# Identity matmuls in four idle places of TensorE, and the last placement of weights split over two engines

## The chip, the cores and the metric

The kernel runs on all 8 cores of one Trainium2 chip, as two dies of four cores (0 to 3 and 4 to 7). No core talks to another: each computes a quarter or an eighth of the work by itself. The metric is the device time of the slowest core in microseconds. Five engines work side by side on a core and wait for one another through semaphores: PE (TensorE; its weight loads are shown as PEld), DVE (VectorE), ACT (ScalarE), POOL (GpSimd) and SP (SyncE, which here only issues DMAs). Everything is float32, so one matmul of the program stands as two matmul records in the trace, and one transpose as one.

## The reference, cut to what matters

The input x has 4 sequences of 256 tokens of width 256. Three layers follow, each as `x = layernorm(x + layer(x))`.

1. A gated linear attention with 16 heads of width 128. Queries, keys, values and a slot weight w are projections of x followed by a causal convolution over 4 tokens and a SiLU; a decay g is a log-sigmoid of a low-rank projection, and beta a sigmoid. Two states are carried over the 256 tokens:

```python
Sk = Sk * gt[:, :, None, :] + k_t[..., :, None] * bw[:, :, None, :]
Sv = Sv * gt[..., None] + bw[..., None] * v_t[:, :, None, :]
s = jnp.einsum('bhd,bhdm->bhm', q_t, Sk) * SCALE
a = jax.nn.softmax(s, axis=-1)
o_t = jnp.einsum('bhm,bhmd->bhd', a, Sv)
```

The output is normed per head, gated, and projected by Wo.

2. A mixture of four experts of width 256 that are slices of a context; each token goes to the expert that its token id names: `silu(x W) * (x W)`, times W again.

3. A mixture of six experts of width 176. The mean of the tokens of a sequence is multiplied with a gate matrix, a softmax of it picks two experts, and both are applied to every token of the sequence with a GELU between.

## The kernel before, in words

Two cores share a sequence: both compute the attention and the first mixture for all its 256 tokens, and in the last layer each takes its half of the tokens. The 16 heads are worked through in G = 4 groups of 4 heads; a tile then has 128 partitions and N = 4 x 256 = 1024 columns, in two halves of HC = 512, or in NBLK = 8 blocks of 128.

The recurrence is not run token by token. It is split into 8 levels: level l joins neighbouring runs of 2^(l-1) tokens, and products of decays (`lev`, filled by POOL and ACT) connect them. All engines run programs written out by hand, in a fixed order, and each names the semaphore counts that it waits for. No planner is involved.

**Start.** SP issues the loads: `x_t` first, then the projection weights of w, then the rest (L508 and after). PE waits for a tile of ones from DVE (semaphore `one`), runs `keep_warm(9, ones_f, J[1])`, that is 9 matmuls of the ones with themselves that nobody reads, and then, when `x_t` and the first weights have landed, `pe_piece(pe, 0, 0)` (L583): the first piece of the first group's projections. ACT multiplies a piece's result with one convolution tap (L987) and DVE adds the three others (L1244). Twelve such pieces make up a group; the pieces of group h + 1 are woven into the levels of group h.

**A group.** The body of each engine runs the 8 levels, then the softmax over the slots: PE transposes the logits, DVE takes maxima, ACT does the exponentials (L1157), PE transposes back (L808), and DVE (L1401) and ACT (L1160) copy the two halves of the probabilities to `a_t`. Then the level weights: for each of the 8 levels, in the order `weight_order(h)`, the probabilities times the decays (`ap_t`) are made either by POOL (L1670) or, for the places k in `vector_places(h)`, by DVE (`scaled_probs`, L1358, one instruction for each half), and PE multiplies them with the keys' weights (`near_tiles`, L822; L854 and L858 for levels 7 and 8). DVE selects the near ones into `ws_t` (L1415, L1424), ACT copies (L1178) them into the block-diagonal tile `wd_t`, once for partitions 0 to 63 and once for 64 to 127 (semaphore `wps`). PE waits for `vcs`, `wps`, `w7s` and `wxs`, and multiplies `wd_t` (L873) and `wx_t` (L876) with the values: the group's outputs, into the banks MP[0] and MP[1]. ACT squares them (L1193), DVE sums the squares (L1451), ACT and DVE make the norm and DVE applies it (L1462), PE transposes (L896), DVE applies the gate (L1488), and PE multiplies with Wo (`wo_product`, `last_wo_product`, L690).

In the first three groups PE has projection pieces of the next group to do in the waits. In the last group there is no next group, and the order of the levels differs (`W_ORDER_LAST`).

**After the groups.** DVE adds the residual and norms (L1526, L1499, L1506, L1508, L1511; POOL makes the inverse root, L1687). PE meanwhile runs `keep_warm(12, out=TP[0])`: 12 identity matmuls (L609). Then transposes (L909), `expert_in` (L921) and `expert_out` (L930) of the four experts; DVE adds and norms again (L1517 to L1511); PE sums the tokens with matmuls of one column (L951), transposes this core's half (L909) and makes the gate logits (L960, six columns); DVE picks the experts in some ten small steps, while PE multiplies with W1 in 9 chunks (L970) into six banks, which ACT frees with the GELU (L1229) and DVE weights (L1588). Then come 9 pairs of matmuls with W2 (L977), the last norm, and the store.

What the change touches: `keep_warm` is

```python
def keep_warm(count, src=ident, out=TP[1]):
    for _ in range(count):
        nc.tensor.matmul(out[:, 0:P], src, src, start=True, stop=True)
```

Of the kernel before, what the change touches and what calls it, by code (L numbers as in the profile page):

```python
# [27 lines left out]
ACT = mybir.ActivationFunctionType  # L28
# [3 lines left out]
P = 128  # L32
# [6 lines left out]
G = H // NS  # L39
# [3 lines left out]
NBLK = N // P  # L43
# [8 lines left out]
TS = 64  # L52
# [13 lines left out]
AP_VECTOR = (1, 3, 5)  # L66
# [3 lines left out]
def vector_places(h):  # L70
    return AP_VECTOR_LAST if h == G - 1 else AP_VECTOR
# [10 lines left out]
def weight_order(h):  # L82
    return W_ORDER_LAST if h == G - 1 else W_ORDER
# [4 lines left out]
def turn_order(h):  # L88
    return (0, 1) if h == G - 1 else HALF_ORDER
# [68 lines left out]
def build(nc, a):  # L158
# [3 lines left out]
    def sbuf(name, cols, dt=F32):  # L162
        t = nc.sbuf_tensor(name, [P, cols], dt)
        tensors.append(t)
        return t.__enter__()

    def psum(name):
        t = nc.psum_tensor(name, [P, 512], F32)
        tensors.append(t)
        return t.__enter__()  # L170

    def sem(name):
        t = nc.semaphore(name)
        tensors.append(t)
        return t.__enter__()
# [19 lines left out]
    wd_t = sbuf("wd_t", N)  # L195
    ws_t = sbuf("ws_t", NBLK * TS)
# [11 lines left out]
    ones_f = sbuf("ones_f", P)  # L208
# [7 lines left out]
    J = [psum("j0"), psum("j1")]  # L216
    TP = [psum("t0"), psum("t1")]
# [59 lines left out]
    def p_right(par, l):  # L277
        if l == LEVELS:
            return p8.rearrange("p (n h) -> p n h", h=P)
        return halves(p_of(par, l), 1 << (l - 1))[:, :, 1, :]  # L280

    def right(t, l):
        return halves(t, 1 << (l - 1))[:, :, 1, :]
# [25 lines left out]
    def compact(t, l):  # L309
        return t.rearrange("p (n h) -> p n h", h=1 << (l - 1))  # L310
# [62 lines left out]
    w_d = sem("level_weights")  # L373
    wsl = sem("near_weights_selected")
    wps = sem("near_weights_placed")
    w7s = sem("level_seven_placed")
    wxs = sem("cross_weights_copied")
    o_d = sem("outputs")
# [180 lines left out]
    def pe_piece(pe, h, i, bank=None):  # L559
        which, half = i // 2, i % 2  # L560
        pe.wait_ge(d_w[which], 16 * (h + 1))
        if bank is not None:
            pe.wait_ge(e_f1s, 2)
        elif i < 2:
            if h > 0:
                pe.wait_ge(cvt, 3 * HP * (CONV_PIECES * h - 1 + i))
            if i == 1 and h > 2:
                pe.wait_ge(wo_a, h - 2)
        elif i < 6 or h == 0:
            pe.wait_ge(cvt, 3 * HP * (CONV_PIECES * h + i - 1))  # L570
        elif i < CONV_PIECES:
            pe.wait_ge(sgd, 4 * h + i - 3)
        elif i < CONV_PIECES + 2:
            pe.wait_ge(cvt, 3 * HP * (CONV_PIECES * h + i - 3))
        else:
            pe.wait_ge(sgd, 4 * h + i - CONV_PIECES - 1)
        for j in range(HP):
            s = half * HP + j
            out = (bank or J[i % 2])[:, j * T:(j + 1) * T]
            if which <= T_V:  # L580
                for c in range(DC):
                    o = which * KIND_COLS + (c * NS + s) * P
                    mm = nc.tensor.matmul(out, wts[:, o:o + P], x_t[:, c * T:(c + 1) * T],  # L583
                                          start=(c == 0), stop=(c == DC - 1))
            else:
                o, src = (W_F2, f1_t) if which == T_G else (W_G2, g1_t)
                mm = nc.tensor.matmul(out, wts[:, o + s * P:o + (s + 1) * P], src[:, :], start=True, stop=True)  # L587
        mm.then_inc(proj, 1)
# [16 lines left out]
    def _(pe):  # L605

        def keep_warm(count, src=ident, out=TP[1]):
            for _ in range(count):
                nc.tensor.matmul(out[:, 0:P], src, src, start=True, stop=True)  # L609

        pe.wait_ge(one, 1)
        keep_warm(9, ones_f[:, :], J[1])
        pe.wait_ge(d_x, 16)
        pe_piece(pe, 0, 0)

# [23 lines left out]
        def w_norms(h):  # L639
            pe.wait_ge(w2s, h + 1)  # L640
            if h > 0:
                pe.wait_ge(wsl, 7 * h)
            for half, bank in enumerate(norm_banks(h)):
                cols = slice(half * HC, (half + 1) * HC)
                mm = sum_slots(bank[:, :], w2_t[:, cols])
            mm.then_inc(ssq, 1)
# [58 lines left out]
        def body(h, par, n, last, ahead):  # L705
# [126 lines left out]
            for k, l in enumerate(weight_order(h), 1):  # L832
# [14 lines left out]
                out = WB[k]  # L847
# [15 lines left out]
            if not last:  # L863
                w_norms(h + 1)

            pe.wait_ge(vcs, 2 * h + 2)
            pe.wait_ge(wps, 2 * (h + 1))
            pe.wait_ge(w7s, h + 1)
            pe.wait_ge(wxs, h + 1)

            for i in range(NBLK):
                out = MP[i // 4][:, i % 4 * P:(i % 4 + 1) * P]
                mm = nc.tensor.matmul(out, wd_t[:, i * P:(i + 1) * P], vc_t[:, i * P:(i + 1) * P],  # L873
                                      start=True, stop=(i % 2 == 0))
                if i % 2:
                    mm = nc.tensor.matmul(out, wx_t[:, i // 2 * P:(i // 2 + 1) * P], vc_t[:, (i - 1) * P:i * P],  # L876
                                          start=False, stop=True)
                if i % 4 == 3:
                    mm.then_inc(o_d, 1)
# [9 lines left out]
            elif ahead:  # L889
                pe_piece(pe, h + 2, 0)  # L890


            for n, half in enumerate(turn_order(h)):
                pe.wait_ge(ons, 2 * h + n + 1)
# [3 lines left out]
                mm.then_inc(ont, 1)  # L898

        heads(pe, body)  # L900

        pe.wait_ge(wxs, G)
# [23 lines left out]
        def expert_out(e):  # L926
            pe.wait_ge(xhs, e + 1)
            for i in range(TB):
                for ef in range(e * DC, (e + 1) * DC):
                    mm = nc.tensor.matmul(MP[i][:, 0:D], h_sb[:, ef * T + i * P:ef * T + (i + 1) * P],  # L930
                                          ctx_sb[:, ef * F_X:(ef + 1) * F_X],
                                          start=(ef == 0), stop=(ef == E_X * DC - 1))
                if e == E_X - 1:
                    mm.then_inc(y_d, 1)
# [8 lines left out]
            expert_out(e - 2)  # L943
        expert_out(E_X - 2)
        expert_out(E_X - 1)

        pe.wait_ge(ln_x, 2 * TB)
        for c in range(DC):
# [82 lines left out]
    def _(act):  # L1031
# [43 lines left out]
        def body(h, par, n, last, ahead):  # L1075
# [95 lines left out]
            tiles = lambda x, w: x.rearrange("p (i t) -> p i t", t=w)  # L1171
# [3 lines left out]
            act.wait_ge(wsl, 7 * h + 7)  # L1175
            for q in range(P // TS):
                rows = slice(q * TS, (q + 1) * TS)
                nc.scalar.activation(tiles(wd_t[rows, :], P)[:, :, q * TS:(q + 1) * TS],  # L1178
                                     tiles(ws_t[rows, :], TS), ACT.Copy).then_inc(wps, 1)
            if not last:  # L1180
                act.wait_ge(w_d, 9 * h + 8)
                nc.scalar.activation(wd_t[0:P // 2, :].rearrange("p (i t) -> p i t", t=P)[:, :, P // 2:P],
# [67 lines left out]
    def _(dve):  # L1250
# [17 lines left out]
        def qk1_product(h, par):  # L1268
            nc.vector.tensor_tensor(compact(qk1_t, 1), right(pt(par, T_Q), 1), left(pt(par, T_K), 1),
                                    ALU.mult).then_inc(qks, 1)  # L1270
# [35 lines left out]
        def body(h, par, n, last, ahead):  # L1306
# [44 lines left out]
            def scaled_probs(k, half):  # L1351
                l = weight_order(h)[k - 1]
                u = 1 << (l - 1)
                n = HALF // (2 * u)
                o = k % APS * HALF + half * HALF // 2
                if k > APS:
                    dve.wait_ge(w_d, 9 * h + k - APS + 1)
                ap = nc.vector.tensor_tensor(compact(ap_t[:, o:o + HALF // 2], l), right(MP[half][:, :], l),  # L1358
                                             p_right(par, l)[:, half * n:(half + 1) * n, :], ALU.mult)
                if half:  # L1360
                    ap.then_inc(apv, 1)
# [37 lines left out]
                wo_add(h - 1, SP_[1])  # L1399
            dve.wait_ge(at_d, 2 * h + 1)  # L1400
            nc.vector.tensor_copy(a_t[:, 0:HC], MP[0][:, :]).then_inc(ats[0], 1)  # L1401
            for k in AP_VECTOR:
                scaled_probs(k, 0)
            dve.wait_ge(ats[1], h + 1)
            for k in AP_VECTOR:
                scaled_probs(k, 1)
            for k in vector_places(h)[len(AP_VECTOR):]:
                scaled_probs(k, 0)
                scaled_probs(k, 1)

# [3 lines left out]
            tiles = lambda x, w: x.rearrange("p (i t) -> p i t", t=w)  # L1414
# [17 lines left out]
            if not last:  # L1432
                dve_taps(dve, h + 1, nxt, 2 * T_V + 1)
                qk_product(h + 1, nxt)
                qk1_product(h + 1, nxt)
            if last:
                dve.wait_ge(d_tail[0], 16)
                nc.vector.tensor_scalar(eid[:, :], tok, float(TID_PER_EXPERT), None, ALU.is_ge).then_inc(ge1, 1)
                for e in range(2, E_X):
                    dve.wait_ge(ge1, e - 1)  # L1440
                    nc.vector.scalar_tensor_tensor(eid[:, :], tok, float(e * TID_PER_EXPERT), eid[:, :],
                                                   ALU.is_ge, ALU.add).then_inc(ge1, 1)
# [49 lines left out]
            if not is_first(h) and h < G - 2:  # L1492
                wo_add(h - 1, J[1])

        heads(dve, body)


# [31 lines left out]
        blocks = lambda t: [t[:, i * D:(i + 1) * D] for i in range(TB)]  # L1529
# [244 lines left out]
```

## Time and profile before

| | |
|---|---|
| runs shown | 297.33, 298.6 and 319.46 us, median 298.6 us |
| the profiled execution | 299.0 us; span of its slowest core (core 5) 297.2 us, so 1.8 us lie around the span |
| spans of its eight cores | 290.9 us (core 6) to 297.2 us (core 5) |
| busy on core 5 | PE 274.5 us (92%), DVE 220.9 us (74%), ACT 199.4 us (67%), POOL 138.9 us (47%) |

Unless another core is named, every row and every moment is of core 5, in us from the start of its span. A busy PE may be slow: the granted clock (PEclk) is 1.00 where the engine had its full clock, 2.4 GHz, and 0.50 at the lower level, 1.2 GHz. Ends of matmuls are modelled, and a line of the timeline stands for as many instructions as its count says. In the first microseconds, before the clock first changes, the record has no event, and the durations of the matmuls show the level.

### The profile page before, as it was taken

What the parts mean: (1) busy time and instruction counts of PE and PEld (TensorE: products, weight loads), DVE (VectorE), ACT (ScalarE), POOL (GpSimd) and SP (SyncE); (2) the same over time, 40 slices, a digit from 0 to 9 for tenths busy, and PEclk for the clock granted to TensorE, in tenths of its full rate; (3) what the DMA queues carried; (4) which work ended last, traced back from release to release, by engine and by line L of the source; (5) the groups of instructions that cost most, each with busy time, mean ns of one, the idle gap of its engine ahead of it and who ended that gap; (6) DMA issues with size and microseconds to landing.
All of it is one profiled execution on the core that took longest, in us unless ns stands there. A gap on an engine that the chain in (4) does not pass through costs nothing.

```text
span 297.2 us, 6766 instructions; the slowest of 8 cores (290.9 to 297.2 us)
## 1 busy us (share of the span) xinstructions
PE 274.5 (92%) x2620; PEld 232.7 (78%) x2620; DVE 220.9 (74%) x478; ACT 199.4 (67%) x355; POOL 138.9 (47%) x115
## 2 busy tenths in 40 slices
PE   5999799999999899999999999999999966999593
PEld 5787677888987689888878888986788865878492
DVE  1396698995899999768889996899978745343552
ACT  1378989858989894887988857988974544023160
POOL 0004089831896994249589731887940700000000
PEclk9999999999999999999999999999999987799869
DMA  7959752222211122220030000007800000000000
GB/s 151 312 144 227 207 186 74 71 73 71 75 49 48 49 74 73 70 73 2 3 141 2 0 3 0 4 0 233 306 8 0 4 2 0 0 1 3 0 0 18
DMA packets 6256, 20.49 MB, mean 69 GB/s; under 512 B 832, under 2 KB 1360, under 8 KB 5968
## 3 DMA queue, kind: packets, MB, share of 16 engines
q1 hardware_dynamic: 6224, 20.05, 22.3%
q8 instruction: 21, 0.34, 0.5%
q14 instruction: 11, 0.09, 0.1%
HBM read 19.90 MB, written 0.15 MB: 67 GB/s over the span
## 4 chain that ended last, share of the span: by engine, by line
PE 63%; DVE 11%; issue 8%; ACT 1%; POOL 0%; POOLq 0%; DVEq 0%
PE j L583 9%; PE s L767 8%; PE s L822 5%; PE t L822 4%; PE t L748 4%; PE j L690 4%; PE m L730 4%; PE j L587 4%; PE m L873 2%; DVE pre L1244 2%; PE m L930 2%; PE s L636 2%; PE j L598 2%; PE m L663 1%; PE j L921 1%
## 5 line engine op out<-in xcount | busy, mean ns | idle before, releaser
L1244 DVE SCALAR_TENSOR_TENSOR pre<-j,taps_t,pre 128x255 f32<-128x255 f32 (+2 forms) x192 | 77.4, 471 | 15.2 <-ACT pre L987 15.2
L583 PE MATMUL j<-x_t,wts 128*128 128x256 f32 x232 | 57.0, 390 | 5.5 <-DVE pre L1244 3.6
L583 PEld LDWEIGHTS j<-x_t,wts 128*128 128x128 f32 x232 | 43.3, 195 | 14.9 <-issue 9.9
L1649 POOL TENSOR_TENSOR s_t<-s_t,tm_t 128x512 f32<-128x512 f32 x21 | 26.9, 1280 | 21.2 <-DVE tm_t L1336 21.1
L987 ACT ACTIVATE pre<-j,taps_t 128x256 f32<-128x256 f32 x64 | 26.8, 476 | 14.1 <-PE j L583 14.1
L1670 POOL TENSOR_TENSOR ap_t<-a_t,lev 128x512 f32<-128x512 f32 x15 | 19.8, 1348 | 32.8 <-ACT a_t L1160 32.8
L767 PE MATMUL s<-am_t,rt_t 128*128 128x128 f32 x224 | 29.7, 276 | 0.5 <-DVE am_t L1317 0.3
L1687 POOL TENSOR_TENSOR sm<-sm 128x2 f32<-128x2 f32 (+1 forms) x3 | 2.0, 654 | 56.4 <-DVE sm L1508 56.4
L767 PEld LDWEIGHTS s<-am_t,rt_t 128*128 128x128 f32 x224 | 27.4, 192 | 1.1 <-DVE am_t L1317 0.5
L1115 ACT ACTIVATE rt_t<-t 128x512 f32<-128x512 f32 x28 | 16.5, 590 | 15.0 <-PE t L748 15.0
L1626 POOL TENSOR_TENSOR lev<-lev 128x512 f32<-128x512 f32 x20 | 24.6, 1228 | 0.0
L1336 DVE TENSOR_TENSOR tm_t<-s,lev 128x512 f32<-128x512 f32 x28 | 19.3, 689 | 6.9 <-PE s L767 6.4
L1618 POOL TENSOR_TENSOR lev<-lev 128x512 f32<-128x512 f32 x20 | 22.6, 1132 | 1.1 <-ACT lev L1087 1.1
L1087 ACT ACTIVATE lev<-lev 128x1024 f32<-128x1024 f32 x20 | 22.5, 1123 | 0.0
L1601 POOL TENSOR_TENSOR pre<-pre,beta_b 128x1024 f32<-128x1024 f32 x4 | 9.5, 2364 | 24.0 <-DMA beta_b<-beta_scratch 23.6
L730 PEld LDWEIGHTS m<-pre,ap_t 128*64 128x64 f32 x384 | 13.1, 137 | 7.3 <-issue 5.1
L1123 ACT ACTIVATE a_t<-lev 128x512 f32<-128x512 f32 x24 | 15.3, 639 | 4.1 <-POOL lev L1626 2.8
L1038 ACT ACTIVATE ap_t<-pre 128x512 f32<-128x512 f32 x24 | 15.1, 631 | 2.6 <-PE m L730 2.6
L748 PE MATMUL t<-cst,a_t 128*128 128x128 f32 x96 | 15.6, 285 | 1.2 <-DVE og_t L1488 1.2
L730 PE MATMUL m<-pre,ap_t 128*64 128x64 f32 x384 | 16.5, 228 | 0.0
L1317 DVE TENSOR_TENSOR am_t<-m,cst 128x512 f32<-128x512 f32 x24 | 16.3, 681 | 0.0
L992 ACT ACTIVATE pre<-pre 128x1024 f32<-128x1024 f32 x16 | 16.2, 1055 | 0.1
(217 smaller groups left out, 598.7 us busy)
## 6 DMA issues: line engine op xcount, KB each, us to landing
wts<-in_w_proj SPq DMA_DIRECT2D x16, 512.0 KB, 5.0
wts<-in_w_mix SPq DMA_DIRECT2D x1, 2259.0 KB, 10.8
wts<-in_w_low SPq DMA_DIRECT2D x8, 256.0 KB, 4.3
beta_b<-beta_scratch SPq DMA_DIRECT2D x4, 512.0 KB, 5.2
wo_t<-in_w_o SPq DMA_DIRECT2D x4, 512.0 KB, 7.8
pre<-in_w_ctx SPq DMA_DIRECT2D x1, 1024.0 KB, 8.8
cst<-in_consts SPq DMA_DIRECT2D x1, 608.0 KB, 10.5
lev<-in_w_setup SPq DMA_DIRECT2D x1, 272.0 KB, 6.5
```

What stands on the lines that cost most here:

```text
L583: mm = nc.tensor.matmul(out, wts[:, o:o + P], x_t[:, c * T:(c + 1) * T], start=(c == 0), stop=(c == DC - 1))
L730: mm = nc.tensor.matmul(out[q * PT:(q + 1) * PT, b * PT:(b + 1) * PT], left_tile(kl_t, b, q, l), right_tile(queries, b, q, l), start=True, ...
L748: mm = nc.tensor.transpose(out[:, b * P:(b + 1) * P], src, ident)
L767: mm = nc.tensor.matmul(out[:, b * P:(b + 1) * P], buf(rt_t, l)[:, b * P:(b + 1) * P], buf(am_t, l)[:, b * P:(b + 1) * P], start=True, sto ...
L822: mm = nc.tensor.matmul(bank[q * TS:(q + 1) * TS, i * width:(i + 1) * width], stationary[:, n * TS:(n + 1) * TS], moving[:, n * width:(n + ...
L987: nc.scalar.activation(pt(par, which)[:, s * T:(s + 1) * T], J[i % 2][:, j * T:(j + 1) * T], ACT.Copy, scale=tap_col(h, s, which, TAPS - 1 ...
L1087: nc.scalar.activation(kept_pair(l, u), kept_pair(l - 1, u), ACT.Copy).then_inc(kpt, 1)
L1244: nc.vector.scalar_tensor_tensor(y[:, n:T], J[i % 2][:, j * T:(j + 1) * T - n], tap_col(h, s, which, TAPS - 1 - n), y[:, n:T], ALU.mult, A ...
L1618: nc.gpsimd.tensor_tensor(halves(p_of(par, l), u)[:, :, 1, :], hp[:, :, 1, :], hp[:, :, 0, u - 1:u].to_broadcast([P, N // (2 * u), u]), AL ...
L1626: nc.gpsimd.tensor_tensor(halves(q_of(par, l), u)[:, :, 0, :], halves(qv, u)[:, :, 0, :], hp[:, :, 1, u - 1:u].to_broadcast([P, N // (2 * ...
L1649: nc.gpsimd.tensor_tensor(dst, dst, src, ALU.add).then_inc(sas, 1)
L1670: nc.gpsimd.tensor_tensor(compact(ap_t[:, k % APS * HALF:(k % APS + 1) * HALF], l), right(a_t[:, :], l), p_right(par, l), ALU.mult).then_i ...
```

## The change

Four calls of `keep_warm` are new or longer. At the start 16 matmuls of ones stand where 9 stood. In the last group, 5 identity matmuls stand between the level weights and the waits for the placed weights, and 8 between the outputs and the transposes of the normed outputs. After the experts, 12 stand ahead of the wait for the normed rows. All are put into PE's fixed order without a wait of their own.

The last group's placement of `ws_t` into `wd_t` is divided otherwise. Before, ACT did partitions 0 to 63 for all 8 blocks, then 64 to 127 for all blocks. Now ACT does partitions 0 to 63, blocks 0 to 3 and then blocks 4 to 7, and DVE does partitions 64 to 127 in the same two steps, with a semaphore of its own (`wpv`). PE waits for the first step of both before block 0, and for the second step before block 4. On DVE the two copies stand ahead of the four instructions that make the expert ids, of `numerators(1)` and of the sum's square.

In all groups, DVE's order of the `scaled_probs` differs: it was first halves of places 1, 3 and 5, the wait for ACT's half of the probabilities, second halves of 1, 3 and 5, then (last group) place 7; it is first halves of 1 and 3, the wait, second halves of 1 and 3, then place 5 (and 7) with both halves.

```diff
         pe.wait_ge(one, 1)
-        keep_warm(9, ones_f[:, :], J[1])
+        keep_warm(16, ones_f[:, :], J[1])
         pe.wait_ge(d_x, 16)
         pe_piece(pe, 0, 0)
...
+            if last:
+                keep_warm(5, out=J[0])
+
             pe.wait_ge(vcs, 2 * h + 2)
-            pe.wait_ge(wps, 2 * (h + 1))
+            if last:
+                pe.wait_ge(wps, 2 * h + 1)
+                pe.wait_ge(wpv, 1)
+            else:
+                pe.wait_ge(wps, 2 * (h + 1))
             pe.wait_ge(w7s, h + 1)
             pe.wait_ge(wxs, h + 1)
 
             for i in range(NBLK):
+                if last and i == NBLK // 2:
+                    pe.wait_ge(wps, 2 * h + 2)
+                    pe.wait_ge(wpv, 2)
...
+            if last:
+                keep_warm(8, out=J[0])
+
             for n, half in enumerate(turn_order(h)):
                 pe.wait_ge(ons, 2 * h + n + 1)
...
         expert_out(E_X - 2)
         expert_out(E_X - 1)
+        keep_warm(12, out=TP[1])
 
         pe.wait_ge(ln_x, 2 * TB)
...
             for q in range(P // TS):
                 rows = slice(q * TS, (q + 1) * TS)
-                nc.scalar.activation(tiles(wd_t[rows, :], P)[:, :, q * TS:(q + 1) * TS],
-                                     tiles(ws_t[rows, :], TS), ACT.Copy).then_inc(wps, 1)
+                if last:
+                    blocks = slice(q * NBLK // 2, (q + 1) * NBLK // 2)
+                    nc.scalar.activation(tiles(wd_t[0:TS, :], P)[:, blocks, 0:TS], tiles(ws_t[0:TS, :], TS)[:, blocks, :],
+                                         ACT.Copy).then_inc(wps, 1)
+                else:
+                    nc.scalar.activation(tiles(wd_t[rows, :], P)[:, :, q * TS:(q + 1) * TS],
+                                         tiles(ws_t[rows, :], TS), ACT.Copy).then_inc(wps, 1)
...
-            for k in AP_VECTOR:
-                scaled_probs(k, 0)
+            scaled_probs(AP_VECTOR[0], 0)
+            scaled_probs(AP_VECTOR[1], 0)
             dve.wait_ge(ats[1], h + 1)
-            for k in AP_VECTOR:
-                scaled_probs(k, 1)
-            for k in vector_places(h)[len(AP_VECTOR):]:
+            scaled_probs(AP_VECTOR[0], 1)
+            scaled_probs(AP_VECTOR[1], 1)
+            for k in vector_places(h)[2:]:
                 scaled_probs(k, 0)
                 scaled_probs(k, 1)
...
             if last:
+                dve.wait_ge(wsl, 7 * G)
+                for n in range(2):
+                    blocks = slice(n * NBLK // 2, (n + 1) * NBLK // 2)
+                    nc.vector.tensor_copy(tiles(wd_t[TS:P, :], P)[:, blocks, TS:P],
+                                          tiles(ws_t[TS:P, :], TS)[:, blocks, :]).then_inc(wpv, 1)
                 dve.wait_ge(d_tail[0], 16)
```

## Rows read from the trace of the kernel before

**Rows 1.** Spans of the cores: span, mean granted TensorE clock.

```profile
core 5: 297.2 us, clock 0.971
core 6: 290.9 us, clock 0.981
```

**Rows 2.** The page's chain of work that ended last, by engine.

```profile
PE 63%; DVE 11%; issue 8%; ACT 1%; POOL 0%; POOLq 0%; DVEq 0%
```

**Rows 3.** Busy by stretch: length, PE, PEld, DVE, ACT, POOL (counts), PEclk, DMA share, GB/s.

```profile
241.00:243.26 2.26, 0.01 (x1) 0.03 (x1) 2.07 (x5) 1.34 (x3) 0.00 (x0) 0.85 0.00 0
243.26:248.72 5.46, 5.46 (x24) 5.17 (x24) 1.23 (x4) 1.80 (x2) 0.00 (x0) 0.50 0.01 3
...
281.35:288.30 6.95, 6.95 (x37) 6.65 (x37) 4.50 (x22) 4.35 (x10) 0.00 (x0) 0.60 0.00 0
```

**Rows 4.** Timeline, start on core 5: start, length, engine, line, tiles, count, [idle before].

```profile
1.05 4.21 PE L609 MATMUL j<-ones_f 128*128 128x128 f32 x18 [1.05 <-DVE ones_f L1251]
7.22 3.57 PE L583 MATMUL j<-x_t,wts 128*128 128x256 f32 x8 [1.96 <-DMA wts<-in_w_proj]
11.86 2.43 DVE L1244 SCALAR_TENSOR_TENSOR pre<-j,taps_t,pre 128x255 f32<-128x255 f32 x6 [9.78 <-ACT pre L987]
```

**Rows 5.** Timeline, start on core 4 (two rows), then core 6 (two rows).

```profile
6.48 1.97 PE L583 MATMUL j<-x_t,wts 128*128 128x256 f32 x8 [1.30 <-DMA wts<-in_w_proj]
9.51 2.43 DVE L1244 SCALAR_TENSOR_TENSOR pre<-j,taps_t,pre 128x255 f32<-128x255 f32 x6 [7.43 <-ACT pre L987]
...
5.36 2.66 PE L583 MATMUL j<-x_t,wts 128*128 128x256 f32 x8
9.08 2.43 DVE L1244 SCALAR_TENSOR_TENSOR pre<-j,taps_t,pre 128x255 f32<-128x255 f32 x6 [7.00 <-ACT pre L987]
```

**Rows 6.** Timeline, last group on core 6.

```profile
236.77 1.10 PE L822 MATMUL s<-ap_t,bw_t 128*64 128x32 f32 x32
240.12 0.68 PE L873 MATMUL m<-vc_t,wd_t 128*128 128x128 f32 x4 [2.25 <-issue]
...
242.65 0.39 PE L876 MATMUL m<-vc_t,wx_t 128*128 128x128 f32 x2
...
246.91 4.78 PE L690 MATMUL j<-wo_t,og_t 128*128 128x256 f32 x16
```

**Rows 7.** Timeline, last group on core 5.

```profile
231.91 1.12 PE L822 MATMUL s<-ap_t,lev 128*64 128x32 f32 x32 [0.17 <-DVE ap_t L1358]
...
239.90 1.10 PE L822 MATMUL s<-ap_t,bw_t 128*64 128x32 f32 x32
241.88 1.28 ACT L1178 ACTIVATE wd_t<-ws_t 64x512 f32<-64x512 f32 x2 [3.16 <-DVE ws_t L1424]
243.26 1.19 PE L873 MATMUL m<-vc_t,wd_t 128*128 128x128 f32 x4 [2.26 <-issue]
250.93 1.25 PE L896 MATMUL s<-cst,am_t 128*128 128x128 f32 x8 [2.21 <-DVE am_t L1462]
252.52 5.38 PE L690 MATMUL j<-wo_t,og_t 128*128 128x256 f32 x16 [0.34 <-DVE og_t L1488]
257.14 0.42 DVE L1526 TENSOR_TENSOR res_t<-j,res_t 128x256 f32<-128x256 f32 x1 [4.11 <-PE j L690]
257.73 2.84 PE L609 MATMUL t<-cst 128*128 128x128 f32 x24
```

**Rows 8.** Timeline, third group on core 5: the product with Wo.

```profile
144.55 3.62 PE L690 MATMUL j<-wo_t,og_t 128*128 128x256 f32 x16
```

**Rows 9.** Timeline, behind the experts on core 5.

```profile
278.56 0.42 ACT L1221 ACTIVATE pre<-pre 128x256 f32<-128x256 f32 x1 [5.85 <-DVE pre L1511]
278.90 1.05 PE L951 MATMUL s<-cst,pre 128*128 128x1 f32 x8 [2.94 <-DVE pre L1511]
280.47 1.02 PE L960 MATMUL m<-wts,rt_t 128*128 128x6 f32 x4 [0.24 <-DVE rt_t L1557]
288.32 4.35 PE L977 MATMUL s<-wts,lev 128*128 128x256 f32 x18
```

More of the change, by code:

```diff
@@ L375, in build @@
     wps = sem("near_weights_placed")
+    wpv = sem("lower_near_weights_placed")
     w7s = sem("level_seven_placed")
```

## The prediction

> **What bounds the kernel now.** I read the spans of the cores first. The slowest core took 297.2 us and the fastest 290.9 us [rows 1], although all eight run the same program on equal amounts of work. So some of the time is not the program's own. The chain of work that ended last comes next: PE holds 63% of it, DVE 11% [rows 2]. The question is then at what rate PE works. The table by stretches says it: behind a standstill from 241.00 to 243.26 the granted clock is at the lower level, 0.50, for the whole of the last group's outputs, and it is 0.60 on average in the products with W1 [rows 3]. At the start the durations show the level: on core 5 eight matmuls of the first piece take 3.57 us, on core 4 the same eight take 1.97 us [rows 4, 5]. In the outputs core 6 is the counter-example: with the same wait ahead of them (2.25 against 2.26 us) its clock held, and they ran from 240.12 to 243.04, 2.92 us, where core 5 needed 5.46 us [rows 3, 6]. So a standstill of this length brings the fall on some cores and not on others. The kernel is bound by PE's chain, and in three places by a PE at half its clock.
>
> **The price of an identity matmul.** It stands as two records of 128 columns. The call of 12 that is already there behind the product with Wo took 2.84 us for 24 records, 0.118 us each [rows 7]. At the low level the 18 records at the start took 4.21 us, 0.234 us each [rows 4].
>
> **Start, 16 for 9.** The 9 end at 5.26; PE then stands for 1.96 us until the first weights land, and the first piece runs slowly [rows 4]. 32 records at the low price end at 1.05 + 7.49 = 8.54; if the clock rises on the way, the second part costs half, and they end a little behind the landing at 7.22. I take 7.4, because on core 4 the clock was up when the first piece came, behind 9 matmuls only [rows 5]. At the full clock DVE's first add follows 3.03 us after the first piece's start [rows 5], so at 10.4 instead of 11.86: -1.4. The ends are -1.6 (start at 7.22) and +1.3 (all low: 8.54 + 4.64 = 13.2, the 4.64 being core 5's own distance in [rows 4]). Does it come through to the end? Core 6's first add is 2.78 us earlier than core 5's, and its last product of level weights starts 3.13 us earlier [rows 4 to 7]. So all of it does.
>
> **Order of the scaled probabilities.** In the last group PE stood 0.17 us for place 1 [rows 7]. That product is now ready one half-tile sooner, so -0.2; between 0 and four times that, if each group had such a gap.
>
> **The placement and the 5.** ACT's two copies of 512 columns took 1.28 us and PE began 0.10 us behind them [rows 7]. Now PE waits for a copy of 256 columns on each of two engines. The nearest row is ACT's copy of 256 columns, 0.42 us [rows 9], so PE starts at 241.88 + 0.42 + 0.10 = 242.40 instead of 243.26: -0.9. The ends are -1.0 (a half costs 0.32) and 0 (two engines on one tile hinder each other). The second step comes 0.42 us after the first and is wanted 12 records, some 1.4 us, later: nothing. The 5 identity matmuls are 10 records, 1.18 us from 241.00, and end at 242.18 behind the waits' cover; at the low price they would end at 243.34, 0.9 too late. On DVE the two copies push the expert ids, the second sums of numerators and their square back by some 0.84 us. They are wanted by the norm, which waits for the second half's outputs, 12 records behind the first; I count nothing, at worst 0.8.
>
> **The clock in the outputs.** 24 records that took 5.46 us [rows 3] go at core 6's 2.92 us [rows 6]: -2.5, since PE now stands only some 0.2 us ahead of them; 0 if the clock falls all the same.
>
> **The 8.** 16 records, 1.89 us, lie in the wait of 2.21 us for the normed outputs [rows 7]: nothing; at the low price 3.74 us, so 1.5 too late.
>
> **The product with Wo.** DVE's add came 4.62 us after its start, with 12 of the 16 records behind it [rows 7]. In the third group 16 took 3.62 us [rows 8], so 12 take 2.7: -1.8, between 0 and -1.9.
>
> **The 12 behind the experts.** They are as many as the call that took 2.84 us [rows 7] and lie in a wait of 2.94 us [rows 9], which a 0.1 us margin covers; at the low price 5.6 us, 2.7 too late.
>
> **The products with W1.** 9 chunks, 36 records, fill 281.35 to 288.30 at a mean clock of 0.60 [rows 3]. At 0.118 us they take 4.25 us, -2.7; the gate logits ahead of them would go from 1.02 [rows 9] to some 0.5 us, so -3.2 if the clock holds, 0 if it falls as before. Here cover is thin: from the end of the 12 until 281.35 [rows 3] PE has matmuls of one and of six columns, two transposes and two waits [rows 9]. That is 2.7 us of little work instead of 6.2 us of little or none. I take half, -1.6, as a low stretch that is shorter or falls on fewer records.
>
> **Sum:** -1.4 - 0.2 - 0.9 - 2.5 - 1.8 - 1.6 = -8.4 us on core 5. From the profiled execution's 299.0 us that gives **290.6 us**. The median of the runs shown is 0.4 us lower, 298.6, so this is -2.7%. The other cores should come out near it: core 6, which had the start and the outputs for nothing, is at 290.9 + 1.8 = 292.7 us and still gets the order, the placement and the tail's half, 2.7 us, plus part of the Wo term, and loses about 1 us where its first piece now waits behind the 16. What is left between the cores is the landing of the first weights (before 5.36 to 7.22 us in [rows 4, 5]).
>
> **Rivals.** (a) The tail holds its clock wholly: 290.6 - 1.6 = 289.0. For it speaks that the standstill is filled, against it the one-column matmuls. (b) The clock falls again in the normalisation: between the 8 and the product with Wo PE has only 8 transposes and two waits, 2.3 us in all. The Wo term is lost: 292.4. Core 6 speaks for it: its clock was up in the outputs, and yet its product with Wo took 4.78 us [rows 6] against the 3.62 us of [rows 8]; against it, core 6 had the whole wait there without an instruction. The Trainium skill, page "TensorE: Matmul & The Clock Gate", Part 4 (PE-mode transpose), says that transposes do not count as a busy PE in the way that matmuls do; by that rule this case gets likelier, 292.4 instead of 290.6, and no row here shows a stretch of transposes alone that could settle it. (c) The tail gets nothing: the clock falls in the thin stretch, later than before, and the low time moves on to the same products: 292.2. (d) The change does not do what it says: identity matmuls do not hold the clock in the last group or the tail. Then 2.5, 1.8 and 1.6 are lost: 296.5. Against it: the call of 12 behind the product with Wo. (e) Slower: the identity matmuls meet a low clock and stand ahead of real work. The price is 1.3 at the start, 1.5 for the 8, 2.7 for the 12; the placement gains nothing since the 5 end at 243.34; the order gives 0.2. 299.0 + 5.3 = 304.3. It decides where a call's records cost more than its cover: above 2.21 / 16 = 0.138 us for the 8, 2.94 / 24 = 0.122 us for the 12. Against it: the mean of 0.85 over the standstill from 241.00 means that the clock was up when it began [rows 3], and the eight records at 278.90 took 0.13 us each [rows 9], near the full price.
>
> **How the numbers follow.** The forecast has 0.45, (a) 0.15, (b) 0.15, (c) 0.11, (d) 0.10, (e) 0.04. A measurement of this kernel tells about 2% from no change, so faster means under 292.6 and slower above 304.6. The forecast but for a tenth of it, all of (a), and half of (b) and (c), which lie 0.2 and 0.4 below the bound, make 0.41 + 0.15 + 0.13 = 0.69, and I say 0.70 for faster. (d), the rest of these, and half of (e) make 0.27 for within 2%. 0.03 is left for slower. The range goes from 288.0, (a) with the start's and the placement's better ends and some more, to 294.5, where (b) and (c) come together, 294.0, and a little beyond; it leaves out (d) and (e), 0.14, and the extremes below.
>
> **What would show it.** In the profile of the changed kernel: the first piece at about 2 us for its eight records on every core, and DVE's first add near 10.4. L873 starting some 1.4 us behind the last L822 instead of 2.26, and the 24 records of the outputs in about 2.9 us on all cores with PEclk 1.00. L690 in 3.6 us; if it is 4.5 or more with PEclk below 1, (b). L970 in 4.3 to 5.5 us; 7 us means (c). The waits before L896 and L951 still end on DVE; if one ends on L609's own records instead, (e) is at work there. The prediction is wrong as a whole if the cores still differ by 6 us, which would mean that the clock was not what set them apart, or if the start's gain does not reach the last group.

## The result, and the profile after

The changed kernel took 290.81 us in the median, the kernel before 298.82 us beside it: a ratio of 0.9743, with a 95% interval of [0.9708, 0.9779]. It is faster, and the forecast was 290.6 us. Some executions of a kernel fall into a slower state, in which one die has a lower clock; the ratios leave them out, and the medians without them are 298.60 us before, 293.31 us in e1_start9, 296.17 us in e4_waits_only, 292.28 us in e11_split_load and 293.11 us in e12_split_and_fill. The sum behind the forecast holds less well than the total, as the table below shows.

First the spans of the cores and the page's chain of work that ended last, after.

```profile
core 3: 287.7 us, clock 0.994
...
core 7: 288.2 us, clock 0.999
...
PE 64%; DVE 9%; issue 6%; ACT 3%; POOL 0%; POOLq 0%; DVEq 0%
```

The eight cores lie between 286.8 and 288.2 us; before, 6.3 us separated the two of [rows 1]. PE still holds the chain [rows 2], and it now holds it at its full clock.

The timeline of core 7, the slowest after (start, length, engine, line, tiles, count, [idle before]):

```profile
1.05 5.26 PE L610 MATMUL j<-ones_f 128*128 128x128 f32 x32 [1.05 <-DVE ones_f L1271]
7.50 1.97 PE L584 MATMUL j<-x_t,wts 128*128 128x256 f32 x8 [1.19 <-DMA wts<-in_w_proj]
10.53 2.42 DVE L1264 SCALAR_TENSOR_TENSOR pre<-j,taps_t,pre 128x255 f32<-128x255 f32 x6 [8.45 <-ACT pre L1002]
...
239.91 1.38 PE L610 MATMUL j<-cst 128*128 128x128 f32 x10
240.86 0.72 ACT L1195 ACTIVATE wd_t<-ws_t 64x256 f32<-64x256 f32 x2 [3.16 <-DVE ws_t L1444]
240.86 0.49 DVE L1460 COPY wd_t<-ws_t 64x256 f32<-64x256 f32 x2
241.38 0.68 PE L884 MATMUL m<-vc_t,wd_t 128*128 128x128 f32 x4
...
244.13 1.95 PE L610 MATMUL j<-cst 128*128 128x128 f32 x16
246.50 1.26 PE L910 MATMUL s<-cst,am_t 128*128 128x128 f32 x8 [0.42 <-DVE am_t L1487]
248.09 3.69 PE L691 MATMUL j<-wo_t,og_t 128*128 128x256 f32 x16 [0.33 <-DVE og_t L1513]
...
269.69 2.84 PE L610 MATMUL t<-cst 128*128 128x128 f32 x24
272.80 1.05 PE L966 MATMUL s<-cst,pre 128*128 128x1 f32 x8 [0.27 <-DVE pre L1536]
279.28 4.35 PE L992 MATMUL s<-wts,lev 128*128 128x256 f32 x18
```

The first piece takes 1.97 us where core 5 took 3.57 [rows 4]. The 16 matmuls of ones are done at 6.31, ahead of the weights, and PE still stands for 1.19 us. In the last group the standstills of 2.26 and 2.21 us [rows 3, 7] are filled with records of L610, and what is left of the second is 0.42 us. The product with Wo takes 3.69 us instead of 5.38 [rows 7].

The same core by stretches (length, PE, PEld, DVE, ACT, POOL with counts, PEclk, DMA share, GB/s): placement, outputs, transposes and product with Wo, and the tail from the one-column matmuls to the product with W2.

```profile
239.98:241.38 1.40, 1.32 (x12) 1.16 (x11) 1.22 (x3) 0.52 (x2) 0.00 (x0) 1.00 0.00 0
241.38:244.30 2.92, 2.92 (x26) 2.92 (x27) 2.59 (x6) 2.09 (x3) 0.00 (x0) 1.00 0.03 6
246.50:251.03 4.53, 4.20 (x22) 3.47 (x23) 1.96 (x4) 1.12 (x1) 0.00 (x0) 1.00 0.00 0
272.80:279.28 6.48, 6.24 (x50) 5.62 (x50) 4.68 (x22) 4.10 (x12) 0.00 (x0) 1.00 0.00 0
```

PEclk reads 1.00 in all four, where [rows 3] had 0.50 in the outputs and 0.60 in the products with W1.

Put end to end, the slowest core of before (5) and of after (7) differ as follows. The columns are lengths in us; the forecast's terms stand beside them.

| stretch | before | after | difference | forecast |
|---|---|---|---|---|
| to DVE's first add | 11.86 | 10.53 | -1.33 | -1.4 |
| to the end of the last level weights | 229.14 | 229.45 | +0.31 | -0.2 |
| to the first output | 2.26 | 1.40 | -0.86 | -0.9 |
| the outputs | 5.46 | 2.92 | -2.54 | -2.5 |
| to the product with Wo | 3.80 | 3.79 | -0.01 | 0 |
| the product with Wo | 5.38 | 3.69 | -1.69 | -1.8 |
| to the one-column matmuls | 21.00 | 21.02 | +0.02 | 0 |
| to the product with W2 | 9.42 | 6.48 | -2.94 | -1.6 |
| to the end | 8.88 | 8.92 | +0.04 | 0 |

The span lost 9.0 us, 0.6 more than the 8.4 forecast, but the time lost only 8.2: the profiled execution of after lies 2.6 us above its span, that of before 1.8. So the nearness of 290.6 to 290.81 is partly luck.

### The profile page after: what moved, and what is told of

Its sections match the earlier page's. It is cut to its first block, busy times and chain, and to the rows that moved or that the text cites. A ratio compares the mean times of both kernels' runs of the same rounds, so it can differ in the third digit from the quotient of the medians.

```text
span 288.2 us, 6897 instructions; the slowest of 8 cores (286.8 to 288.2 us)
## 1 busy us (share of the span) xinstructions
PE 272.6 (95%) x2684; PEld 232.0 (80%) x2684; DVE 221.1 (77%) x480; ACT 198.3 (69%) x355; POOL 137.9 (48%) x115
## 4 chain that ended last, share of the span: by engine, by line
PE 64%; DVE 9%; issue 6%; ACT 3%; POOL 0%; POOLq 0%; DVEq 0%
PE j L584 10%; PE s L768 8%; PE s L823 5%; PE t L823 5%; PE t L749 4%; PE m L731 4%; PE j L588 4%; PE j L691 3%; PE m L944 2%; PE s L637 2%; PE m L884 2%; PE j L599 2%; DVE pre L1264 1%; PE m L664 1%; PE j L935 1%
## 5 line engine op out<-in xcount | busy, mean ns | idle before, releaser
L584 PE MATMUL j<-x_t,wts 128*128 128x256 f32 x232 | 55.4, 382 | 4.8 <-DVE pre L1264 3.6
L584 PEld LDWEIGHTS j<-x_t,wts 128*128 128x128 f32 x232 | 42.3, 190 | 13.7 <-issue 9.1
```

## The experiments

The theory was the forecast's: what the change gives is mostly PE's clock, held by the identity matmuls in each standstill, and a smaller part is the shorter placement; each place acts by itself. The rivals were that the waits alone do it (the placement shortens the standstill enough), that the start's gain is swallowed later, and that transposes would not hold the clock. A second run of the changed kernel itself (e9_after_again) bounds the scatter. All other kernels are edits of the changed one.

### e1_start9: the start back at 9

```diff
-        keep_warm(16, ones_f[:, :], J[1])
+        keep_warm(9, ones_f[:, :], J[1])
```

> The changed kernel with 9 matmuls of ones at the start, as before, and all else of the change. Theory A (the clock sets the cores apart, and what the start loses comes through to the end): on some cores the first piece takes 2.4 to 3.7 us again instead of 1.97, DVE's first add on the worst core comes at 11.5 to 12.1 us instead of 10.5, and the slowest core's time is 1.0 to 1.6 us above the changed kernel's 290.8: about 292.1. Theory B (the start is hidden behind loads or DVE work later): the first add is late all the same, but the time stays at 290.8 +- 0.4.

Measured: 293.45 us, ratio 0.9804 [0.9776, 0.9832]. The timeline of its slowest core, 2, at the start:

```profile
8.04 3.75 PE L584 MATMUL j<-x_t,wts 128*128 128x256 f32 x8 [3.36 <-DMA wts<-in_w_proj]
```

The first piece is slow again behind a standstill of 3.36 us, DVE's first add comes at 12.86, 2.33 us later than on core 7 of after, and the last level weights end at 242.00, 2.0 us later than after's 239.98. Over the eight cores the first add comes at 11.38 on the average (10.25 in after), 1.14 us later, and the level weights end 1.09 us later. So the delay reaches the last group whole: the start counts. The 2.5 us between the times (293.31 and 290.81) exceed the 1.0 to 1.6 expected: three of its cores, the slowest among them, also lost the clock in the tail, which on core 2 makes 7.97 us from the one-column matmuls to W2 instead of 6.48.

### e2_no5_8 and e4_waits_only: without the 5 and the 8, and without any of the four

```diff
-            if last:
-                keep_warm(5, out=J[0])
...
-            if last:
-                keep_warm(8, out=J[0])
```

> The changed kernel without the 5 and the 8 identity matmuls of the last group; placement and order stay. Theory A (these matmuls hold the clock): PE stands 1.4 us ahead of the outputs and 2.2 us behind them, the clock falls in one or both on nearly every core, the outputs take 2.9 to 5.5 us, the product with Wo 4.3 to 5.4 us instead of 3.69: 1.7 to 4.2 us more, about 293.5. Theory B (the shorter wait for the placement is what helps, and 1.4 us of standstill no longer costs the clock): outputs 2.9 us, Wo 3.7 us on all cores, 290.8 +- 0.4.

e4_waits_only also goes back to 9 at the start and takes out the 12; only the placement and the order stay.

> No new identity matmul at all (9 at the start, none in the last group or behind the experts); the placement on two engines and the new order of the scaled probabilities stay. Theory A: only the shorter waits are left, 0.9 and 0.2 to 0.3 us, with the low clock as in the kernel before, about 297.5; three single losses (1.3, 2.7 and 2.2) on top of 290.8 would give 297.0. Theory B (the waits are the gain): 290.8 to 292.

Measured: e2_no5_8 292.96 us, 0.9825 [0.978, 0.987]; e4_waits_only 296.26 us, 0.991 [0.9888, 0.9932]. The timelines of the last group, core 1 of e2_no5_8 first, then core 0 of e4_waits_only:

```profile
240.49 0.68 PE L881 MATMUL m<-vc_t,wd_t 128*128 128x128 f32 x4 [1.42 <-ACT wd_t L1189]
245.61 1.57 PE L904 MATMUL s<-cst,am_t 128*128 128x128 f32 x8 [2.21 <-DVE am_t L1481]
247.20 4.98 PE L691 MATMUL j<-wo_t,og_t 128*128 128x256 f32 x16
```

```profile
239.20 0.68 PE L881 MATMUL m<-vc_t,wd_t 128*128 128x128 f32 x4 [1.39 <-ACT wd_t L1188]
246.34 4.41 PE L691 MATMUL j<-wo_t,og_t 128*128 128x256 f32 x16
```

Two things are to be seen. The product with Wo loses its clock where the 8 are missing: 4.26 to 4.98 us on 5 of 8 cores of e2_no5_8, 4.36 to 5.0 on all 8 of e4_waits_only, 3.69 on all 8 of after. On that core 1 the stretch with 0.50 is 246.41:249.82, and it begins 0.8 us behind the end of the wait of 2.21 us, when PE is at work again. The outputs, however, mostly keep the full clock without the 5: the first four records take 0.68 us (1.19 in [rows 7]) behind a standstill of 1.4 us. They took 2.92 us on 12 of the 16 cores of these two kernels. So the shorter placement alone does most of what the forecast gave to the 5. And e4_waits_only, which keeps this, gained only 2.5 us of 7.8. No run leaves out the 8 alone; but on 9 of the 13 cores that lost the clock in the product with Wo the outputs had held it, so there the fall goes with the wait that the 8 fill.

### e5_old_place and e10_old_place_again: the old placement with the 5 in front

Both restore the old placement (ACT does both partition halves over all blocks, PE waits for both) and keep all identity matmuls. The second is the first again, as its size was a surprise.

```diff
-            if last:
-                pe.wait_ge(wps, 2 * h + 1)
-                pe.wait_ge(wpv, 1)
-            else:
-                pe.wait_ge(wps, 2 * (h + 1))
+            pe.wait_ge(wps, 2 * (h + 1))
```

> The changed kernel with the last placement as before: ACT alone, first partitions 0 to 63 of all blocks, then 64 to 127. Theory A (the wait for the placement lies on the path, the clock is held by the identity matmuls): L873's counterpart starts 2.26 us behind the last level weights instead of 1.40, the clock holds all the same because the 5 fill 1.4 us of it, so +0.9 us: about 291.7. Rival: with 0.9 us more of standstill the clock falls in the outputs on some cores, +1.6 to 2.5 more: 293 to 294. Theory B (the placement is not on the path): 290.8 +- 0.3.

> The changed kernel with the old placement once more, since its first timing, about 293.0 between 292.85 and 293.3 for most executions, is 2.2 us above the changed kernel where the rows show 0.86 us on every core. If 0.86 us is all, 291.7; if the longer standstill costs something more in most executions, 293 again, and the rows of the slowest core should show where.

Measured: 293.26 us, 0.982 [0.9786, 0.9853], and 293.21 us, 0.982 [0.9788, 0.9851]. The timeline of e5_old_place, core 0:

```profile
239.15 1.28 ACT L1186 ACTIVATE wd_t<-ws_t 64x512 f32<-64x512 f32 x2 [3.17 <-DVE ws_t L1432]
240.53 0.68 PE L877 MATMUL m<-vc_t,wd_t 128*128 128x128 f32 x4 [0.95 <-issue]
```

The outputs begin 2.26 us behind the last level weights, 0.86 later than after, on every core, and they take 2.92 us on all 16 cores. With this, either remedy alone mostly holds the clock in the outputs, and the 5 do it more surely:

| outputs at 2.92 us | without the 5 | with the 5 |
|---|---|---|
| old placement, 2.26 us | 1 of 8 cores (before) | 16 of 16 |
| new placement, 1.40 us | 12 of 16 | 8 of 8 (after) |

These terms overlap, so the -2.5 can't be credited to the 5. Of the 2.0 to 2.5 us that both lost against the two medians of the changed kernel (291.26 and 290.81), these rows explain 0.86. The tail fell on 3 and 4 of the 8 cores, the slowest of e10_old_place_again among them; whether that has to do with the placement stays open.

### e6_old_order: the old order of the scaled probabilities

```diff
-            scaled_probs(AP_VECTOR[0], 0)
-            scaled_probs(AP_VECTOR[1], 0)
+            for k in AP_VECTOR:
+                scaled_probs(k, 0)
```

(and the second halves likewise)

> The changed kernel with the old order of the scaled probabilities on DVE. If the order matters, PE stands 0.17 us for place 1 of the last group again and the span grows by 0.2 to 0.3 us, 291.1; in the other groups nothing. If it does not matter, 290.8; either is within what a timing tells, so the rows decide.

Measured: 291.4 us, 0.9765 [0.973, 0.9799]. The timeline, core 0:

```profile
230.64 1.13 PE L823 MATMUL s<-ap_t,lev 128*64 128x32 f32 x32 [0.17 <-DVE ap_t L1378]
```

The gap of 0.17 us of [rows 7] is back on every core. From the first product of `a_t` to the end of the level weights the last group takes 10.42 us here and before, 10.09 after: 0.33 us, near the -0.2 of the forecast and below what the times can show.

### e3_no12: without the 12 behind the experts

```diff
-        keep_warm(12, out=TP[1])
```

> The changed kernel without the 12 identity matmuls behind the experts. Theory A (they hold the clock in the tail): from the one-column matmuls to the end of the products with W2 it takes 13.5 to 13.8 us again on every core instead of 10.8, the products with W1 6.0 to 7.0 us instead of 4.5. Against cores that kept their clock that is 2.9 us, against a slowest core that lost it for a while some 1.4 us: 292.2 to 293.7, about 293. Theory B (the tail is bound by DVE's small steps and the GELUs): W1 6 to 7 us but the end within 0.5 us, 290.8 to 291.3.

Measured: 293.09 us, 0.9815 [0.9792, 0.9837]. The timeline and a stretch of core 7:

```profile
272.78 1.05 PE L965 MATMUL s<-cst,pre 128*128 128x1 f32 x8 [2.95 <-DVE pre L1535]
...
274.22:281.05 6.83, 6.71 (x31) 6.71 (x32) 3.99 (x20) 3.88 (x9) 0.00 (x0) 0.50 0.00 0
```

The wait of [rows 9] is back, and behind it lies a stretch of 6.83 us at 0.50. The clock fell on all 8 cores, and the products with W1 took 5.69 to 7.15 us. The 12 are worth 1.8 to 2.3 us, against the two medians of the changed kernel (291.26 and 290.81).

### e7_transposes: transposes of the identity in place of the 5, 8 and 12

As many records as before, 10, 16 and 24, each a transpose instead of half a matmul.

```diff
+        def warm_turns(count, out):
+            for _ in range(count):
+                nc.tensor.transpose(out[:, 0:P], ident, ident)
...
-                keep_warm(5, out=J[0])
+                warm_turns(10, J[0])
```

> The changed kernel with transposes of the identity in place of the 5, 8 and 12 identity matmuls, twice as many (10, 16, 24), since a transpose is one record and a float32 matmul two: the same number of records at the same places. If transposes keep TensorE's clock up as matmuls do: 290.8 +- 0.5, PEclk 1.00 in outputs, Wo and tail. If they count for less (the rule of the Trainium skill, page TensorE: Matmul & The Clock Gate, Part 4): the clock falls in the last group and the tail as without them, 294 to 296.3.

Measured: 291.46 us, 0.9767 [0.9734, 0.98]. The whole last stretch of the group on core 0, and its product with Wo:

```profile
238.56:252.50 13.94, 12.98 (x96) 11.73 (x96) 9.44 (x23) 5.19 (x10) 0.61 (x1) 1.00 0.01 2
...
246.68 3.69 PE L695 MATMUL j<-wo_t,og_t 128*128 128x256 f32 x16 [0.34 <-DVE og_t L1517]
```

With transposes in both waits, outputs and product with Wo took 2.92 and 3.69 us on all 8 cores. The Trainium skill, page "TensorE: Matmul & The Clock Gate", Part 4 (PE-mode transpose), says that transposes do not count as a busy PE in the way that matmuls do. In the last group this kernel does not bear it out: PEclk is 1.00 through both waits. In the tail the clock fell on 5 of its 8 cores, but with matmuls there it also fell on 22 of 64 (eight profiles), so the tail does not tell the two apart.

### e8_fill_tail: one more behind the experts, two behind the one-column matmuls

```diff
-        keep_warm(12, out=TP[1])
+        keep_warm(13, out=TP[1])
...
         mm.then_inc(mn_d, 1)
+        keep_warm(2, out=TP[1])
```

> The changed kernel with 13 instead of 12 identity matmuls behind the experts and 2 more behind the one-column matmuls. Theory A (the clock falls on some cores in the thin stretch between the identity matmuls and the products with W1, and the slowest core of most runs is one of them): the fall goes on all or nearly all cores, the products with W1 take 4.5 us everywhere; the slowest core gains 0 to 1.5 us, less 0.1 to 0.2 us for the delayed transposes: 290.0. If it was not that: 290.9 to 291.0.

Measured: 289.95 us (289.87 to 290.02), 0.9717 [0.9684, 0.9749]. The timeline and two stretches of core 4 (span 288.1 us, the slowest 288.2):

```profile
273.54 0.69 PE L610 MATMUL t<-cst 128*128 128x128 f32 x4
...
272.60:274.90 2.30, 2.18 (x18) 2.09 (x18) 0.93 (x3) 0.48 (x2) 0.00 (x0) 1.00 0.00 0
274.90:279.20 4.30, 4.28 (x36) 4.00 (x36) 3.85 (x21) 3.74 (x10) 0.00 (x0) 1.00 0.00 0
```

The two matmuls cost 0.26 us (2.30 instead of 2.04 from the one-column matmuls to W1), of which 0.14 are left at W2 (6.62 instead of 6.48), and the products with W1 take 4.39 us on all 8 cores. In e12_split_and_fill, which has the same edit, they did so on all 8 again: 0 falls on 16 cores against 22 on 64. This is the fastest version. Its interval overlaps with that of the changed kernel.

### e9_after_again: the changed kernel once more

> The changed kernel itself once more, beside the three others of this call on one chip: 290.5 to 291.3, as before. Its slowest core in most executions has its products with W1 at 6.0 instead of 4.5 us.

Measured: 291.26 us, 0.9771 [0.9726, 0.9816]. One of its six executions took 294.62 us, with one core at 292.7 us and a mean clock of 0.980 (the others 286.4 to 288.8 us). In the profile, of another execution, the tail's clock fell on 3 of 8 cores, the slowest (4) among them. In the first profile it fell on one, core 3:

```profile
270.87 1.05 PE L966 MATMUL s<-cst,pre 128*128 128x1 f32 x8 [0.27 <-DVE pre L1536]
274.07:277.49 3.42, 3.42 (x18) 3.42 (x17) 2.88 (x14) 2.85 (x7) 0.00 (x0) 0.50 0.00 0
278.83 4.35 PE L992 MATMUL s<-wts,lev 128*128 128x256 f32 x18
```

On core 3 PEclk is 0.50 for 3.42 us, and from the one-column matmuls to W2 it takes 7.96 us: 1.46 less than the 9.42 of core 5 before, and 1.48 more than core 7's 6.48.

### e11_split_load and e12_split_and_fill: the first weights in two transfers

The first piece waits for the first half of the weights only. e12_split_and_fill adds the edit of e8_fill_tail.

```diff
-        load_kind(0, T_W)
+        for n in range(2):
+            sp.dma_start(heads_of(wts[:, 0:KIND_COLS], n), heads_of(a["w_proj"][0, T_W], n)).then_inc(d_w0 if n == 0 else d_w[T_W], 16)
...
+        if h == 0 and i == 0:
+            pe.wait_ge(d_w0, 16)
```

> The changed kernel with the first weights loaded in two parts, for the first two heads and then for the others, and the first piece waiting for the first part alone. Theory A (the start is now set by the landing of the first weights and comes through to the end): the first piece starts at 5.5 to 6.5 instead of 6.6 to 7.6 us, behind the 16 matmuls of ones that end at 5.9 to 7.3, and the time falls by 0.5 to 1.0 us: 290.0. Theory B (later loads or DVE bind next): the first add is earlier, the last level weights are not, 290.8.

> The split load and the filled tail (13, and 2 behind the one-column matmuls) together. If both gains are real and on the same chain, 289.95 less 0.5 to 1.0: 289.2; if the start does not come through, 289.9.

Measured: 292.73 us, 0.979 [0.9761, 0.982], and 293.16 us, 0.9791 [0.9759, 0.9822]: both misses. The timeline of e11_split_load, core 2, with the issue of the setup load there and on core 2 of after:

```profile
3.12 0.44 SPq L515 DMA_DIRECT2D lev<-in_w_setup  x1
9.58 2.43 DVE L1270 SCALAR_TENSOR_TENSOR pre<-j,taps_t,pre 128x255 f32<-128x255 f32 x6 [7.50 <-ACT pre L1008]
9.86 1.04 PE L625 MATMUL m<-x_t,lev 128*16 128x256 f32 x4 [1.34 <-DMA lev<-in_w_setup]
13.73 2.43 DVE L1270 SCALAR_TENSOR_TENSOR pre<-j,taps_t,pre 128x255 f32<-128x255 f32 x6 [1.72 <-ACT pre L1008]
...
2.11 0.43 SPq L512 DMA_DIRECT2D lev<-in_w_setup  x1
```

The first add does come earlier here, at 9.58 (on the average of the cores at 10.09, in after at 10.25), but PE then stands 1.34 us for the setup load, and the second run of adds starts at 13.73, on core 7 of after at 13.27. The edit itself has a part in this: behind the split load the setup load is issued 1.0 us later, and on the average of the cores it lands at 9.37 instead of 8.64. So these runs do not show what earlier first weights alone would give. On the slowest core of e11_split_load (1) PE also stood 0.90 and 0.95 us at two fixed places, and on that of e12_split_and_fill (2) the clock fell for 6.8 us from 135.84, in the middle of the kernel; the last section comes back to both.

## Why the prediction was right or wrong

- **What bounds it** held: PE's chain, at half its clock in three places. The spread of the cores nearly went when the clock held.
- **The start** measured -1.33 for -1.4. On cores 0, 4, 5 and 6 it went as worked out: the first piece follows the last of the 16 without a standstill. On core 7 the clock rises among the 16, which end 1.19 us before the first piece. **"All of it does" come through** held, though the table seems to say otherwise: between the first add and the end of the level weights core 7 after needs 0.31 us more than core 5 before. That is scatter between cores. Over all eight this stretch averages 229.21 us before (228.4 to 230.4) and 228.88 after (228.4 to 229.5), and in e1_start9 the delay arrived whole. 0.26 of what core 7 lost is a longer standstill of PE near 134 us (last section).
- **The order** was forecast at -0.2 and gave -0.33.
- **Placement and the 5**: -0.86 for -0.9. ACT's half took 0.36 us and DVE's 0.245. The push on DVE cost nothing, with 0.22 us of idle left ahead of the next reduction (below). That the 5 are what holds the clock was too simple; the table of the old and new placement shows two remedies that cover each other.
- **The outputs** (-2.54 for -2.5) and **the product with Wo** (-1.69 for -1.8) came as forecast. Rival (b) did not occur: the product took 3.69 us on all 8 cores.
- **The 8 and the 12** are hidden: L910 and L966 wait 0.42 and 0.27 us for DVE, behind the identity matmuls. Rivals (d) and (e) fall with this.
- **The tail** is the term that failed. The sum took half of -3.2 on the ground that the cover is thin; the slowest core gained -2.94, which is rival (a). Thin it is: the half, -1.46 on core 3, is what a core gets on which the clock falls, 22 of 64 cores in the eight profiles with that cover, and e8_fill_tail takes even these falls away. So the term was a mean over two cases, and the case on the slowest core decides.

The tail gave 1.34 us more than its term. Core 7's scatter behind the start takes back 0.5 of that and the time around the span 0.8: that the total lies so near is luck.

DVE's row behind the pushed instructions, core 7 of after:

```profile
243.62 0.69 DVE L1476 TENSOR_REDUCE sm<-a_t 128x4 f32<-128x512 f32 x1 [0.22 <-ACT a_t L1213]
```

DVE still waits for ACT's square here, so the two copies and what they push are done in time, by 0.22 us; the 0.8 us that the forecast allowed at worst came to nothing, but with little to spare.

## What to carry to other kernels

Where one core is slower than another on equal work, read the granted clock behind each standstill of PE: matmuls without a use that end inside the wait cost nothing and can give back as much as they fill, as the 24 records here that take 2.84 us of a wait with a gain of 2.94 us behind it. Look for the thin stretch after the fill too: one-column matmuls and short waits lost the clock on a third of the cores, and three more matmuls, one in the wait ahead and two behind, which cost 0.26 us, ended that on the 16 cores seen. Two remedies for one standstill (a shorter wait, a filled wait) overlap, so test each without the other before crediting either.

## What the runs showed of the hardware

Unexpected were standstills of PE at fixed places of its instruction stream, which no releaser explains ("issue"). They lie behind its 581st and its 1197th matmul record, at 77 to 82 and 132 to 139 us, in before, after and the experiments alike. That is so although 14 more records stand ahead of them after, and the waits of the program moved by 14. They last 0 to 1.23 us and differ between cores and runs. Timelines: core 7 of after, then core 7 of e6_old_order with the stretch behind it, and from the page of before the queue that carries instructions (packets, MB, share).

```profile
134.45 1.01 PE L823 MATMUL s<-ap_t,lev 128*64 128x32 f32 x29 [0.68 <-issue]
```

```profile
79.24 3.02 PE L823 MATMUL s<-ap_t,lev 128*64 128x32 f32 x63 [0.90 <-issue]
...
80.00:90.20 10.20, 10.20 (x110) 9.39 (x107) 6.03 (x14) 4.51 (x9) 5.94 (x5) 0.50 0.21 53
```

```profile
q8 instruction: 21, 0.34, 0.5%
```

In the second the clock falls behind the standstill and stays at 0.50 for 10.2 us, in work without a gap. Such falls, of 3.4 to 10.2 us at 0.50, came on 6 of the 112 cores profiled, behind all three standstills of 1.23 us at the second place (none of the nine of 0.95 us there) and behind three of the four of 0.90 us at the first. The stretch from the first add to the level weights is 2.6 to 5.1 us longer there than the mean of that run's other cores, and single executions become long: core 7 of e6_old_order spans 293.0 us where its other cores lie between 286.7 and 289.4; core 2 of e12_split_and_fill is another. The Trainium skill, page "Runtime: NRT & Kernel Launch", section "Instruction fetch mechanics", says that an engine's instructions are streamed in blocks and that crossing into the next is mostly hidden. Fixed places in the stream fit blocks, while "mostly hidden" does not fit 0.68 us on the slowest core. The transfers fit too: q8 moves 16 KB at a time, and in all 64 standstills of 0.25 us or more at these two places the next record started 1.27 to 1.60 us after such a transfer had ended; no record behind the two places, with or without a standstill, started sooner than 1.2 us after it. So a late block of instructions is the likely cause, but no run here moved a block, and it is not shown.
